# Score matmuls that contract over 64 rows instead of 128, issued in pairs of heads

## The edit

The score matmul reads only the 64 rows in which its head lies, of both operands: even heads rows 0 to 63, odd heads rows 64 to 127. The zeros stay in `k_group` and are not read. In the step, score 1 moves ahead of maxima pair 0, and score 3 ahead of maxima pair 1. The banks, the waits of each matmul and the work of all other engines stay as they are.

```diff
@@ scores
                     wait_for(pe, *bank_free(g, s, "exp", j, prev))
-                    pe.matmul(PS[:, turning_bank(s, "exp", j), 0:BLK - q0], K2[:, j, kt * P:(kt + 1) * P],
-                              Q2[:, j // 2, BLK * b + q0:BLK * (b + 1)], start=True, stop=True).then_inc(e_full, 1)
+                    rows = slice(ROWS * (j % 2), ROWS * (j % 2 + 1))
+                    pe.matmul(PS[:, turning_bank(s, "exp", j), 0:BLK - q0], K2[rows, j, kt * P:(kt + 1) * P],
+                              Q2[rows, j // 2, BLK * b + q0:BLK * (b + 1)], start=True, stop=True).then_inc(e_full, 1)
@@ step
                     scores(g, s, 0, prev)
+                    scores(g, s, 1, prev)
                     if at:
                         maxima(*at, (0,))
-                    scores(g, s, 1, prev)
                     if s >= LAG:
                         product(g, s - LAG)
                     elif prev is not None:
                         product(prev, STEPS + s - LAG)
                     scores(g, s, 2, prev)
+                    scores(g, s, 3, prev)
                     if at:
                         maxima(*at, (1,))
-                    scores(g, s, 3, prev)
```

## The computation

```python
x = x + attn0(layernorm(x)); x = x + ffn0(layernorm(x))
x = x + attn1(layernorm(x)); x = x + ffn1(layernorm(x))
# attn, for each of 16 heads, q and k rotated by position:
scores = einsum('bhqd,bhkd->bhqk', q, k) / sqrt(8)
attn = softmax(where(causal, scores, -inf))
out = einsum('bhqk,bhkd->bhqd', attn, v)
```

## Where the time went without the edit

| what | value |
|---|---|
| median time | 1158.53 us |
| profiled execution: span | 1156.6 us |
| TensorE busy | 1019.5 us (88%) |
| VectorE busy | 848.4 us (73%) |
| ScalarE busy | 761.3 us (66%) |
| score matmuls (L585), busy | 380.6 us, x1186 records |
| value matmuls (L598), busy | 304.8 us, x2560 |
| maxima matmuls (L558), busy | 236.2 us, x1280 |
| exponentials (L828), busy | 628.2 us, x1280, mean 536 ns |
| VectorE maxima (L719), busy | 656.4 us, x640, mean 1059 ns |

### Profiler output for the unedited kernel

The page is one execution under the profiler, slowest core; times in us unless marked ns, Lnnn a source line. Parts: engine busy times, 40 slices in busy tenths (PEclk is TensorE's granted clock), DMA queues, the critical chain, the costliest instruction groups (busy, mean ns, idle before and its releaser), DMA issues.

```text
span 1156.6 us, 22208 instructions
## 1 busy us (share of the span) xinstructions
PE 1019.5 (88%) x6855; PEld 376.6 (33%) x6949; DVE 848.4 (73%) x1212; ACT 761.3 (66%) x1539; POOL 189.2 (16%) x424
## 2 busy tenths in 40 slices
PE   2776999998999999987985689999999989999888
PEld 1551232322232223223654322323222323222246
DVE  7888967895788778854578888778768866885153
ACT  2851777776777677776457247777767767777752
POOL 4430111201020102012023210102011101121000
PEclk9875999999999999999898769999999999999999
DMA  3120001100111020000002201021011110200001
GB/s 96 29 65 20 19 20 38 38 23 18 38 38 28 12 56 20 1 2 1 1 1 56 56 1 29 11 56 29 22 29 39 28 30 20 56 2 1 1 1 37
DMA packets 36555, 30.84 MB, mean 27 GB/s; under 512 B 4960, under 2 KB 36320, under 8 KB 36448
## 3 DMA queue, kind: packets, MB, share of 16 engines
q1 hardware_dynamic: 35632, 29.31, 9.6%
q10 hardware_dynamic: 816, 0.08, 0.1%
HBM read 2.76 MB, written 1.05 MB: 3 GB/s over the span
## 4 chain that ended last, share of the span: by engine, by line
PE 71%; DVE 14%; ACT 7%; issue 6%; DMA 1%; SPq 0%; DVEq 0%; ACTq 0%; POOLq 0%; POOL 0%
PE ps L585 22%; PE ps L598 22%; PE ps L558 13%; DVE max_parts L719 9%; PE ps L562 5%; ACT work L828 4%; PE ps L1055 3%; PE ps L1065 2%; PE ps L679 2%; PE ps L663 1%; PE ps L609 1%; DVE x_norm L349 1%; PE ps L1007 1%; ACT q_and_k_all L851 1%; DVE ln_var L328 1%
## 5 line engine op out<-in xcount | busy, mean ns | idle before, releaser
L828 ACT ACTIVATE work<-ps 128x512 f32<-128x512 f32 (+3 forms) x1280 | 628.2, 536 | 277.8 <-PE ps L585 216.0
L719 DVE TENSOR_REDUCE max_parts<-ps 128x2 f32<-128x1024 f32 (+3 forms) x640 | 656.4, 1059 | 174.2 <-PE ps L562 133.5
L585 PE MATMUL ps<-q_group,k_group 128*128 128x512 bf16 (+3 forms) x1186 | 380.6, 356 | 23.8 <-issue 12.4
L598 PE MATMUL ps<-work,v_group 128*32 128x512 f32 (+3 forms) x2560 | 304.8, 548 | 4.6 <-ACT work L828 2.3
L558 PE MATMUL ps<-q_and_k_group_max 32*128 32x512 bf16 (+3 forms) x1280 | 236.2, 368 | 52.1 <-DVE max_parts L719 41.7
L585 PEld LDWEIGHTS ps<-q_group,k_group 128*128 128x128 bf16 x1280 | 108.1, 98 | 348.9 <-ACT work L828 210.5
L937 POOL TENSOR_SCALAR_AFFINE_SELECT work<-work 128x512 f32<-128x512 f32 x128 | 82.1, 642 | 439.9 <-ACT work L828 439.5
L558 PEld LDWEIGHTS ps<-q_and_k_group_max 32*128 32x128 bf16 x1280 | 60.3, 91 | 214.5 <-issue 103.6
L562 PE MATMUL ps<-causal_b,ident_b 128*128 128x128 bf16 x512 | 75.0, 230 | 0.0
L598 PEld LDWEIGHTS ps<-work,v_group 128*32 128x32 f32 x2560 | 50.6, 108 | 70.8 <-ACT work L828 32.3
L679 PE MATMUL ps<-ident_b,work 128*128 128x128 bf16 x512 | 42.9, 261 | 15.4 <-ACT work L894 15.4
(11 more groups left out here) (129 smaller groups left out, 584.0 us busy)
## 6 DMA issues: line engine op xcount, KB each, us to landing
q_and_k_group_max<-q_and_k_all SPq DMA_DIRECT2D x128, 64.0 KB, 2.0
k_group<-q_and_k_all SPq DMA_DIRECT2D x64, 128.0 KB, 2.4
q_group<-q_and_k_all SPq DMA_DIRECT2D x32, 256.0 KB, 2.5
q_group<-neg_max_rows SPq DMA_DIRECT2D x128, 3.0 KB
x_res<-in_L_attn_x SPq DMA_DIRECT2D x4, 256.0 KB, 5.3
out_x<-x_res SPq DMA_DIRECT2D x4, 256.0 KB, 2.3
w_t<-in_L_ffn_w SPq DMA_DIRECT2D x2, 256.0 KB, 5.8
w_qkv_sb<-in_L_attn_w_qkv SPq DMA_DIRECT2D x1, 192.0 KB, 4.7
```

What stands on the lines that cost most here:

```text
L585: pe.matmul(PS[:, turning_bank(s, "exp", j), 0:BLK - q0], K2[:, j, kt * P:(kt + 1) * P], Q2[:, j // 2, BLK * b + q0:BLK * (b + 1)], start= ...
L598: last = pe.matmul(PS[VW * j:VW * (j + 1), O_BANK, q0:BLK], VG[:, kt, j, :], PR[:, (4 * s + j) % NSLOT, 0:BLK - q0], start=(kt == 0), stop ...
L719: dve.tensor_reduce(MX[:, c, q, 2 * pair:2 * pair + 2], PS[:, S_BANKS + 2 * pair:S_BANKS + 2 * pair + 2, 0:w], AX.X, ALU.max)\
L828: act.activation(PR[:, e % NSLOT, 0:BLK - q0], PS[:, turning_bank(s, "exp", j), 0:BLK - q0], ACT.Exp, scale=SCALE).then_inc(e_done, 1)
```

## A guess before measuring

TensorE was taken to bound steps with maxima, ScalarE the rest. A full step of 1.10 + 0.32 + 0.32 + 0.99 = 2.73 us, against 2.82, and other steps' gains save 21 to 25 us: 1135 us, range 1096 to 1154.

## On the chip

The kernel now needs 2.2% more time.

The changed kernel takes 1185.55 us (median of 4, 1179.32 to 1199.85); the kernel before took 1157.42 us (median of 4) beside it. The ratio is 1.0225, 95% interval 1.0188 to 1.0262: slower, where 1135 us was forecast. The profiled execution is the slowest of the four (span 1198.1 us, mean granted clock 0.876) and is left out of the ratio; the other three took 1179.32 to 1187.84 us at clocks of 0.889 to 0.899, so that its lines show the same lower clock more strongly.

The account below looks back on a forecast made before the run.

Parts of the forecast that it names:

- pairs over 64 rows overlap: Score matmuls on TensorE: a pair over 64 rows each takes one matmul's 0.39 us; TensorE's own work falls 0.55 us a step.
- most of it is lost to the wait for the exponential of score 2: Next step's score 1 starts 1.10 us after score 2, though TensorE is ready at 0.64; a full step gains only 0.09.
- The gain of 21 to 25 us over all steps: Steps with maxima, 7 of 8 groups' worth: some 3 us saved a group of heads, 21 to 25 us in all.
- The steps with the causal matrix: Steps where the causal matrix fills the wait for the exponential: an estimated gain of 0.1 to 0.3 us each.
- nothing happens to the clock: All TensorE work: durations came from the earlier kernel's rows, with no loss of granted clock counted.
- the strongest way to the slower side: Score pairs fail to overlap while exponential waits add 0.05 us over 280 steps: about 1173 us; slower by over 0.5%, chance 0.08.
- the new waits for exponentials bring the clock down: Follow-up rival, TensorE before next step's score 1: with 128 rows, clock 0.90 or less, 1175 us or more; no chance given.
- overlap or shorter steps do it: Follow-up rival, score pairs on TensorE: with only overlapping scores over 64 rows, clock below 0.9, above 1180 us; no chance given.

## Looking back

### Why the prediction was wrong

**The cause.** The change makes TensorE run at 1.2 instead of 2.4 GHz for much longer. In the profiled executions the lower clock holds for some 190 us instead of 24 in 127 to 558 us and 693 to 1167 us of the span, which are attention in the main, and the mean granted clock is 0.876 instead of 0.947. It comes from the contraction over 64 rows: with the new order but 128 rows the kernel took 1151.33 us at a clock of 0.947; with 64 rows in the old order 1462.25 us, with a clock of 0.674 in the profiled execution of 1482.2 us. TensorE's waits don't explain it: in 878 us of attention it was busy for 835.9 us in the changed kernel and for 838.4 with the new order over 128 rows. More work brings the clock back in part: with one score of each step computed twice, in the same 64-row form, the kernel took 1165.27 us, 20 less than the changed one, at a clock of 0.928.

**Where the time went.** The starts of the exponentials, all 1280 of which are in both traces, give the length of each of the 320 steps but the last of each layer. Take for each of the 40 steps of a group the median of those that ran wholly at full clock. The 280 steps with maxima would take 756.5 us before and 746.6 after; what they took above that is 17.0 us before and 64.4 after; the rest, the steps without maxima, 95.2 and 98.2. That is -9.9 + 47.4 + 3.0 = +40.5 us, of the 41.5 between the two profiled executions. The 47.4 are what comes with the lower clock.

**That pairs over 64 rows overlap: right.** Two 64-row scores of 512 columns took the 0.39 us of one.

**That most of it is lost to the wait for the exponential of score 2: right.** The next step's score 1 was expected 1.10 us after score 2 and started after 1.07; a full step was expected at 2.73 us and took 2.70 to 2.71, against 2.82 before.

**The gain of 21 to 25 us over all steps: too large.** At full clock it was 9.9 us. The steps with the causal matrix were to gain 0.1 to 0.3 us each; those in which the maxima are diagonal and the scores full went from 2.83 to 2.82 and from 2.94 to 2.87, and some with narrow scores grew, from 2.57 to 2.79 (the fourth of a group) and from 2.31 to 2.53 (the 24th). Part of it is a cost that the estimate left out. Timeline of TensorE, kernel before, causal matmuls and the score behind them:

```profile
223.54 0.28 PE L562 MATMUL ps<-causal_b,ident_b 128*128 128x128 bf16 x2
223.66 0.33 PE L585 MATMUL ps<-q_group,k_group 128*128 128x256 bf16 x2
```

The changed kernel:

```profile
225.11 0.28 PE L562 MATMUL ps<-causal_b,ident_b 128*128 128x128 bf16 x2
225.33 0.28 PE L586 MATMUL ps<-q_group,k_group 64*128 64x256 bf16 x1
```

A score over 128 rows followed the causal matmuls, of the same shape, after 0.12 us; over 64 rows it follows after 0.22. The Trainium skill, "TensorEngine Tiling (Array Packing)", section Key Properties, says that a change of tiling mode drains the engine; these rows agree, and so does the 0.32 us after a 512-column score where the shape changes, against 0.21 where it doesn't.

**That nothing happens to the clock: the step that failed.** The prediction took every duration from rows at full clock and never asked whether the changed kernel would be granted it: the clock's cost stood at nothing, and in the profiled execution it was 47.4 us. It even named the strongest way to the slower side as pairs that fail to overlap, at 1173 us; they overlapped. The row of the clock in the page before stood at 9 through attention but for the start of each layer, and nothing in it said how near the edge that was. A hint was the pause of some 2 us in the middle of a group of heads, behind which the kernel before fell to the lower clock for 3.4 us in three of four cases. The changed kernel fell there four times, for 27.3 us once and for 3.4 us three times. But more than half of its time at the lower clock, 106 of 190 us, began where TensorE had no pause of over 1 us and where the kernel before stayed at full clock: at the start of a group, for one, it was busy for 3.69 of 4 us and then stayed low for 23.9 us, where the kernel before, busy for 3.73 of 4 us, kept the upper level.

The Trainium skill, "TensorE: Matmul & The Clock Gate", Part 1, tells the clock as granted by how busy TensorE has been. The traces agree that a pause can bring it down; they don't agree that being busy is enough to keep it or to bring it up: the changed kernel lost it after 3.69 busy us of 4, and with 64 rows in the old order the engine was busy for 240 of 240 us at 1.2 GHz.

**Rivals.** That the new waits for exponentials bring the clock down: refuted by the new order over 128 rows, which waits too and keeps 0.947. That overlap or shorter steps do it: not needed, and not excluded as a part. With only the scores that stand alone over 64 rows, where nothing overlaps, the kernel took 1192.75 us, and three of four executions had a clock of 0.917 to 0.919 where before had 0.936 to 0.950; the fastest (1174.25 us) had 0.939, and some 11 us of the loss are not the clock's, but come from a later start of 64-row scores behind causal matmuls. With only the pair that overlaps over 64 rows it took 1166.48 us at clocks of 0.916 to 0.939, as low. The two lose the clock in different places. With the pair the low stretch at the start of each layer is longer (51.2 us against 30.7 and 27.3), and behind it attention has one fall, of 3.4 us; with the lone scores the start is as before, and two pauses in the middle of a group are followed by 37.5 and 10.2 us at the lower clock. That a matmul which leaves half of the array unused while it runs alone is what costs the clock fits the second, but it is not shown.

**What stays open.** Why the old order with 64 rows throughout is so much worse (1462 us) than the new order with them (1186) was not isolated. In the new order both pairs overlap at the lower clock too (two scores in 0.61 us where one takes 0.60), so that the array is full during scores; in the old order two of four scores run alone at either clock. That fits, and with these two over 128 rows the time was 1166 us, but it is an inference. One of 19 executions of the kernel before, on the chip on which the old order with 64 rows was measured, took 1524.42 us at a clock of 0.559, and why is not known either. What exactly the chip counts was not tried.

### What to carry to other kernels

A matmul that contracts over fewer rows for the same result saves no time when it runs alone, and can cost the clock of everything else on TensorE: compare the duration of matmuls that the change did not touch (here the values, 304.8 to 334.5 us) and the row of the granted clock before looking for a wait. Where zeros pad a contraction to the full array, they may be worth keeping: with 128 rows the new order took 0.9955 of the time before (0.9933 to 0.9976), with 64 rows 1.0225, and even 64 rows only for the two scores that overlap in the old order gained nothing (1.0052). An estimate from rows at full clock should give the loss of that clock a price and a chance of its own, and not only at the places where it already dips before.

### What the runs showed of the hardware

- A fully busy TensorE can stay at 1.2 GHz for 240 us and more (old order, 64 rows throughout).
- More work can be faster: 320 score matmuls added to the changed kernel took its mean clock from between 0.876 and 0.899 to between 0.914 and 0.933, and its time from 1185.55 to 1165.27 us.
- The clock can fall without a pause: after 3.69 busy us of 4 at the start of a group of heads the changed kernel ran at 1.2 GHz for 23.9 us, while over 128 rows the same place, busy for 3.73 of 4, kept 2.4 GHz.
- Two 64-row matmuls on separate halves of the rows take the 0.39 us of one; a change from 128 to 64 rows behind a short matmul costs some 0.1 us.
